# A graph layer's gathers: one wait for six free row buffers at every sixth gather

**Profile.** One profiled execution on the slowest core, in us unless ns is written; L12 is line 12 of the kernel. 1 busy time (PEld: TensorE's weight loads), 2 busy tenths in 40 slices (PEclk: granted clock), 3 DMA queues, 4 the chain that ended last, 5 costly groups with the idle time before them and its releaser, 6 DMA issues.

```text
span 2091.8 us, 38062 instructions
## 1 busy us (share of the span) xinstructions
PE 1946.1 (93%) x13324; PEld 1801.8 (86%) x13324; DVE 1381.3 (66%) x2517; ACT 1471.9 (70%) x1626; POOL 1507.0 (72%) x1581
## 2 busy tenths in 40 slices
PE   3899999999999999999999999999999999999997
PEld 1599988889888888888888888888988988988897
DVE  5586766667666757667667667666666766666656
ACT  1487877777776776777776776776777776777773
POOL 2577777777777777777777777777777777777760
PEclk7999999999999999999999999999999999999999
DMA  8464544544544444544444444444444444444443
GB/s 279 107 172 104 113 104 104 113 104 104 113 104 101 111 106 101 112 107 102 111 106 103 112 107 100 109 110 101 107 111 104 106 108 102 106 107 104 104 106 110
DMA packets 246738, 235.05 MB, mean 112 GB/s; under 512 B 27081, under 2 KB 241779, under 8 KB 245907
## 3 DMA queue, kind: packets, MB, share of 16 engines
q0 software_dynamic: 225072, 204.97, 44.2%
q1 hardware_dynamic: 21475, 27.60, 4.2%
HBM read 219.66 MB, written 12.80 MB: 111 GB/s over the span
## 4 chain that ended last, share of the span: by engine, by line
PE 68%; DMA 18%; POOL 7%; issue 4%; DVE 2%; SPq 1%; ACT 1%; ACTq 0%; POOLq 0%; DVEq 0%
PE tb L588 30%; PE ps L558 23%; DMA xg<-xtab,srcT 18%; PE ps L564 8%; POOL xg L469 7%; PE tb L504 4%; SPq L338 1%; DMA eth<-in_edge_type_dram 1%; PE tb L545 1%; PE tb L546 0%; DVE lst L1051 0%; ACT agg L671 0%; ACT xT L679 0%; DVE agg L1075 0%; DVE same L810 0%
## 5 line engine op out<-in xcount | busy, mean ns | idle before, releaser
L469 POOL DMA_INDIRECT xg<-xtab,srcT x1563 | 1502.8, 961 | 522.7 <-issue 253.2
L671 ACT ACTIVATE agg<-ps 128x390 f32 (+1 forms) x1563 | 1439.5, 925 | 570.7 <-PE ps L564 435.9
L868 DVE TENSOR_SCALAR onehot<-iota,segT,vT 128x456 fp32r<-128x456 f32 x1563 | 1119.0, 742 | 395.3 <-PE ps L564 386.8
L588 PE MATMUL tb<-agg,wsb 128*128 128x144 f32 x6370 | 1131.2, 304 | 2.8 <-ACT agg L671 1.5
L558 PE MATMUL ps<-onehot,xg 128*128 128x390 f32 (+1 forms) x3126 | 978.2, 396 | 101.1 <-DMA xg<-xtab,srcT 97.0
L588 PEld LDWEIGHTS tb<-agg,wsb 128*128 128x128 f32 x6370 | 866.8, 191 | 3.1 <-ACT agg L671 1.7
L558 PEld LDWEIGHTS ps<-onehot,xg 128*128 128x128 f32 x3126 | 487.8, 189 | 197.4 <-DMA xg<-xtab,srcT 151.6
L564 PEld LDWEIGHTS ps<-onehot,xg 128*128 128x128 f32 x2930 | 539.7, 189 | 3.8
L564 PE MATMUL ps<-onehot,xg 128*128 128x66 f32 x2930 | 448.2, 234 | 0.0
L504 PE MATMUL tb<-same,identb 128*128 128x512 bf16 x416 | 108.5, 386 | 18.3 <-DVE same L810 18.3
L889 DVE SCALAR_TENSOR_TENSOR tmph<-iota,lastg,tb 128x72 f32<-128x72 f32 x98 | 27.9, 284 | 140.5 <-PE tb L588 138.4
(11 more groups left out here) (112 smaller groups left out, 320.5 us busy)
## 6 DMA issues: line engine op xcount, KB each, us to landing
xg<-xtab,srcT POOLq DMA_INDIRECT x1563, 2.8
xtab<-agg SPq DMA_DIRECT2D x4, 1536.0 KB
hinit<-H SPq DMA_DIRECT2D x1, 3125.0 KB, 10.8
agg<-in_x_dram SPq DMA_DIRECT2D x4, 768.0 KB, 7.2
out_dram<-agg SPq DMA_DIRECT2D x6, 448.0 KB, 3.5
dsth<-in_dst_dram SPq DMA_DIRECT2D x23, 64.0 KB
eth<-in_edge_type_dram SPq DMA_DIRECT2D x23, 64.0 KB
srcr<-in_src_dram SPq DMA_DIRECT2D x12, 64.0 KB
```

The lines of the kernel that those rows point to most:

```text
L469: pool.indirect_dma_start(out=xg[c % RING][:], out_offset=None, in_=xtab.bitcast(F32R), in_offset=bass.IndirectOffsetOnAxis(ap=srcT[t % 2] ...
L588: ins = nc.tensor.matmul(o, wsb[:, r * F:(r + 1) * F], pair_rhs(p, r), start=(r == 0), stop=(r == R - 1))
L671: nc.scalar.activation(agg_group(g)[:, bass.ds(off, n), :], ps[c % NPS][:, 0:n * R].rearrange("f (n r) -> f n r", r=R), ACT.Copy).then_inc ...
L868: nc.vector.tensor_scalar(onehot[o][:].rearrange("p (a b) -> p a b", a=3), iota3[:, :, 0:IW], segT[t % 2][:, k:k + 1], vT[t % 2][:, k:k + ...
```

**Starting point.**

| | before |
|---|---|
| time, median of 3 | 2095.3 us (2093.9 to 2095.36) |
| the profiled execution's own time | 2093.63 us |
| its span | 2091.8 us |
| TensorE matmul busy | 1946.1 us (93%) |
| GpSimd busy | 1507.0 us (72%) |
| ScalarE busy | 1471.9 us (70%) |
| VectorE busy | 1381.3 us (66%) |
| gathers (L469) | 1563, 961 ns on average |
| chain that ended last | PE 68%, DMA 18%, POOL 7%, issue 4% |
| GpSimd's longest idle time before a gather that is put down to TensorE | 2.0 us |

**Reference program.**

```python
seg = dst * R + edge_type                       # R = 65 relations, 200000 edges, sorted by dst
sums = segment_sum(x[src], seg, N * R)          # N = 6250 nodes, 128 features
cnt = segment_sum(ones, seg, N * R)
agg = sums / maximum(cnt, 1)                    # (N, R, 128)
h = einsum('nri,rio->no', agg, W_rel) + x @ W_root + bias + x @ W_res + b_res
h = relu(batchnorm(h) * gamma + beta)
out = layernorm(x + h)
```

**Modification.** GpSimd waits at every sixth gather, from gather 18 on, until the buffers of that gather and of the five after it are free, and not at the five after it. The gather at the head of a group, c, so waits for `agg_ps` at c-11, which is chunk c-12 done. The gathers, their order and their number stay as they are.

```diff
+RUN = 6
...
+    assert RING % RUN == 0 and RUN < RING
...
-                if c >= RING:
-                    pool.wait_ge(agg_ps, c - RING + 2)
+                if c >= RING and c % RUN == 0:
+                    pool.wait_ge(agg_ps, min(c + RUN - 1, NCH - 1) - RING + 2)
                 pool.indirect_dma_start(
```

**After the run.** Run time stayed within half a per cent, up by 0.23%.

| | before | after |
|---|---|---|
| time, median of 32 runs each | 2092.8 us | 2097.52 us |
| ratio, 95% interval | | 1.0023 (1.0017 to 1.0029) |
| the profiled execution's own time | 2093.63 us | 2102.51 us |
| its span | 2091.8 us | 2100.8 us |

The change makes the kernel 4.7 us slower; by the interval of the ratio the loss is between 3.6 and 6.1 us. The median of before was 2095.3 us over its first three runs and is 2092.8 us over 32; the ratio goes by the 32. (One of these 32 took 4723.04 us; the median hardly feels it.) The profiled execution of the changed kernel took longer than any of its 32 timed ones, and its span is 9.0 us over that of before, so the trace has to be split into stretches.

The account below looks back on a forecast made before the run. The prediction took GpSimd's gathers to bound the kernel. To 2095.3 us before it added 4.7 us for the later start of gather 42, giving 2100.0 us, range 2097.0 to 2103.5.

Parts of the forecast that it names:

- That 0.30 us between two gathers is not a wait: Before each GpSimd gather: the 0.30 us is the cost of issuing, so leaving out five waits in six saves nothing.
- The size of the delay: At gather 42, end of the root products: it starts at about 108.5 instead of 103.8 us, 4.7 us later.
- No further waits in the matching stage: Around 151 to 175 us: GpSimd's lead grows back to about 9 chunks, under the 11 at which a head waits.
- The way to the other side: Longer pauses put GpSimd and VectorE out of step, gathers shorten and absorb the loss: 2094 us; no separate chance given.

**Why the prediction was right.**

It gave 2100.0 us, 4.7 us over the kernel before, as the likeliest case; measured were 2097.52 us against 2092.8 us, 4.7 us more, ratio 1.0023 (1.0017 to 1.0029). The absolute time is 2.5 us lower than forecast because the kernel before measured 2092.8 us over 32 runs and not the 2095.3 us of three from which the sum started. That the two differences agree to the tenth of a microsecond is in part luck: the interval of the measured one is 3.6 to 6.1 us, and the delay that the traces show is 4.5 us. The forecast gave 0.62 to a kernel slower by over 0.2% and 0.34 to one within 0.2%; the measured 0.23%, with an interval that starts at 0.17%, only just falls to the first.

**The cause.** GpSimd issues 1563 gathers, one every 1.24 us or a little more. After the root stage (the first chunks, in which TensorE also does the root products) it never waits for anything again: from gather 43 to the last no gap is longer than 0.32 us, and the gaps add up to 463.7 us both before and after. So GpSimd is the bound there, though TensorE is busy 93% of the span and has 68% of the chain that ended last. GpSimd's position at gather 42 is therefore carried to the end. The grouped wait asks at the head of a group for a buffer that only the sixth gather needs, so GpSimd's lead over TensorE at that moment is cut by five chunks, and in the root stage, the only one in which TensorE is slow enough to hold GpSimd up (4.1 us for two chunks, where two gathers take 2.5 us), that costs 4.5 us: gather 42 starts 7.21 us behind TensorE's last full root product in place of 2.73 us. With grouped waits at the first four groups alone (gathers 18 to 41) the kernel took 2099.19 us, ratio 1.003 (1.0018 to 1.0042), with grouped waits from gather 192 on alone 2091.76 us, ratio 1.000 (0.9991 to 1.0009), against 2091.88 us before in the same session.

**That 0.30 us between two gathers is not a wait: right.** It was read off the second gather, where no wait is coded and all row buffers are free, though the profile put 226.3 us of GpSimd's idle time down to TensorE. With every wait coded again, but for the same count as the group's head, the kernel took 2097.83 us, against 2097.52 us with one wait in six. The Trainium skill (DMA: Bandwidth & Descriptors, "Anatomy of one DMA — SWDGE (gpsimd) path") says that DMA engines do not wait on semaphores and that the wait sits on the issuing sequencer before dispatch. The trace agrees: the long idle times, 5.21 us at most in the changed kernel, stand on GpSimd before the gather's instruction.

**The size of the delay: right.** It was worked out from the trace of before: the group that starts at gather 36 is let through just before the last full root product at 101.06 us, its six gathers take 1.245 us each, and chunk 30, for which gather 42 waits, is done at about the same time. That makes gather 42 start at 108.5 us against 103.79 us, 4.7 us later. The trace has 4.48 us against the same product. Gather 42 itself had to wait only 0.1 us more than the usual gap, as the near tie of 108.4 us (gathers) and 108.5 us (chunk 30) had it.

**No further waits in the matching stage: right.** The forecast was a lead of about 9 chunks over TensorE in the stage in which TensorE counts equal edges for the next tile, where a group's head waits at 11. Counted in the trace of the changed kernel, the lead is 11 chunks at gather 42 and at most 8 between 151 and 180 us, and no gap after gather 42 is over 0.32 us.

**The way to the other side, that gathers fall differently against VectorE, get shorter and absorb the loss: it did not happen.** The gathers took 1505.5 us after and 1502.8 us before in the profiled pair, the wrong way for it, and the time from gather 42 to the last went from 1923.3 to 1928.3 us over the traces of six kernels that differ in their waits, with no order in how the waits are coded.

**Bursts and pauses as such cost nothing that could be measured.** With the same groups of six but 23 buffers, so that a group's head waited for the chunk that it waited for before, GpSimd still sat idle 5.25 us before a group, and the kernel took 2093.2 us, ratio 1.0001 (0.9992 to 1.0011), which leaves room for 2.3 us at most; gather 42 again started 2.73 us behind the root product.

**What to carry to other kernels.**

In this kernel GpSimd, which fills a ring of buffers, is the bound from the end of one stage on, and what counts is how far ahead it is when that stage ends; the coarser wait costs time once, at the end of the last stage in which the ring is really full (here 4.5 us, of the 6.2 us that five gathers take). Before counting what waits cost, look at the same gap where no wait is coded: if it is as long there, as here, leaving waits out gains nothing. If waits are to be grouped anyway, as many extra buffers as the group's size less one keep the lead (here 23 in place of 18).

**What the runs showed of the hardware that I had not expected.**

The root stage does not run at the same pace in every execution, and two things were seen to move it. VectorE waits in it for the edge types of the next tile, and went on at 59.10 us in the profiled run of before and at 60.76 us in that of after:

```profile
59.10 0.16 DVE L769 TENSOR_TENSOR tcol<-dsth,dend 128x1 f32<-128x1 int32 x1 [3.39 <-DMA eth<-in_edge_type_dram]
...
60.76 0.16 DVE L771 TENSOR_TENSOR tcol<-dsth,dend 128x1 f32<-128x1 int32 x1 [3.22 <-DMA eth<-in_edge_type_dram]
```

TensorE, which needs VectorE's one-hot matrices, sits idle 2.45 us meanwhile in the kernel before, and then its granted clock is at the lower of its two levels (0.50, 1.2 of 2.4 GHz) for a time that differs. Stretches of the kernel before (us, busy time of PE, PEld, DVE, ACT and POOL, then PEclk, the granted clock as a share of full speed, DMA share, GB/s):

```profile
60.00:62.00 2.00, 0.93 (x4) 0.96 (x4) 2.00 (x5) 0.00 (x0) 1.39 (x3) 0.76 0.49 118
62.00:64.00 2.00, 2.00 (x11) 2.00 (x9) 1.80 (x3) 1.44 (x2) 1.69 (x2) 0.50 0.49 114
64.00:66.00 2.00, 2.00 (x6) 1.07 (x6) 0.00 (x0) 0.89 (x1) 1.39 (x3) 0.89 0.37 82
```

and of the one with 23 buffers:

```profile
62.00:64.00 2.00, 2.00 (x11) 2.00 (x10) 1.98 (x3) 1.40 (x2) 1.66 (x2) 0.50 0.56 123
64.00:66.00 2.00, 2.00 (x5) 1.00 (x4) 0.00 (x0) 0.92 (x2) 1.42 (x2) 0.50 0.35 78
66.00:68.00 2.00, 2.00 (x8) 1.22 (x7) 0.38 (x1) 0.00 (x0) 1.39 (x2) 0.73 0.53 127
```

In the second the clock came back 2.6 us later (at about 67.1 us, against 64.5 us), and the last full root product stood 43.4 us behind the moment at which VectorE went on (59.13 to 102.51 us), against 42.0 us before (59.10 to 101.06 us). The six traces fall into two kinds. Read in stretches of 0.5 us, the clock stays at the lower level for about 3 us in the kernel before, in the changed one and in the one with groups from gather 192 on, and the product stands 42.0 to 42.2 us behind VectorE. It stays there for about 7 us in the other three, and the product stands 43.4 to 43.6 us behind. These three all have grouped waits in the root stage, but so has the changed kernel; with one trace of each, whether the grouping makes the longer kind more frequent is not shown. The kernel with 23 buffers is of the longer kind, and its time leaves at most 2.3 us for it.

Such shifts, 1 to 2 us, are a good part of the 4.5 us studied here; so positions were compared with the root product and not with the start of the trace. On the clock of the trace gather 42 stood 6.2 to 6.7 us later than before in the three kernels that lost time, of which 1.7 to 2.2 us are the product's own lateness.
